# Decoder layer on one core: two PSUM banks in turn for the expert products, the second weight turned later, another order on the scalar engine in the last tiles, the last gelu in two parts

### What does this kernel compute?

```python
# experts: ctx is used as Wg, Wu and Wd alike
g = silu(einsum('bsd,fd->bsf', h, ctx[e])); u = einsum('bsd,fd->bsf', h, ctx[e])
y = einsum('bsf,df->bsd', g * u, ctx[e])          # kept where token's expert == e
# feed-forward
def bitlinear(x, w):                              # x per token to 8 bits, w to -1, 0, 1
    return einsum('bsd,hd->bsh', activation_quant(x), weight_quant(w))
x = x + bitlinear(gelu(bitlinear(layernorm(x), w1)), w2)     # hidden width 2048
```

### What does the change do?

`down(1)`, `down(3)`, `down(5)` and `down(7)` write OUTB, the other early ones QB; up to `down(8)` a product waits only for the `expert_sum` before the last. `output(0)`, the first to use OUTB, waits for the eighth `expert_sum`. The four transposes of `w2_tern` move from iterations 2 to 5 to iterations 6 to 9. On ACT, from iteration 20 on, the two gelu halves stand back to back, and `input_norm`, one tile earlier in the order, and `input_round` stand behind them. For tile 15 the second half's gelu is cut into two parts of 512 columns, each with its own maximum on DVE.

```diff
         def ybank(j):
+            if j < 8 and j % 2:
+                return OUTB[:, :]
             return QB[:, :] if j < PAIRS - 2 else O[:, (j % 2) * 512:(j % 2 + 1) * 512]
...
+        def gelu_parts(t, half):
+            cols = [slice(half * 1024, (half + 1) * 1024)]
+            if t == TILES - 1 and half == 1:
+                cols = [slice(1024, 1536), slice(1536, 2048)]
+            return cols
...
-                if 2 <= j < 6:
-                    a = (j - 2) * 128
+                if 6 <= j < 10:
+                    a = (j - 6) * 128
                     sp.dma_start_transpose(w2t[:, :, a:a + 128], w2_tern[a:a + 128, :]).then_inc(w2t_in, 16)
...
-                elif j >= 1:
-                    pe.wait_ge(x3, j)
+                elif j >= 2:
+                    pe.wait_ge(x3, j - 1 if j <= 8 else j)
...
-                    last.then_inc(hid_ps[half], 1)
+                        if j % 2 or (t == TILES - 1 and half == 1):
+                            last.then_inc(hid_ps[half], 1)
...
                 if t == 0:
                     pe.wait_ge(w2t_in, 64)
+                    pe.wait_ge(x3, 8)
...
-                nc.scalar.activation(H32[t % 2][:, half * 1024:(half + 1) * 1024],
-                                     S[:, half * 1024:(half + 1) * 1024], ACT.Gelu,
-                                     scale=fs1[:, t:t + 1]).then_inc(gelu[half], 1)
+                for i, cols in enumerate(gelu_parts(t, half)):
+                    act.wait_ge(hid_ps[half], t + 1 + i)
+                    nc.scalar.activation(H32[t % 2][:, cols], S[:, cols], ACT.Gelu, scale=fs1[:, t:t + 1]
+                                         ).then_inc(gelu[half], 1)
...
             for j in range(MIX):
-                if tile_at(j, 7) is not None:
+                if j <= DRAIN and tile_at(j, 7) is not None:
                     input_norm(j - 7)
...
-                if tile_at(j, 7) is not None:
+                if j < DRAIN and tile_at(j, 7) is not None:
                     input_round(j - 7)
                 if tile_at(j, 9) is not None:
                     hidden_gelu(j - 9, 1)
+                if j >= DRAIN and tile_at(j, 6) is not None:
+                    input_norm(j - 6)
+                if j >= DRAIN and tile_at(j, 7) is not None:
+                    input_round(j - 7)
...
             def hidden_scale(t):
+                c, q = fst[:, 16 + t % 4:17 + t % 4], fst[:, 14 + t % 2:15 + t % 2]
                 for half in range(2):
...
+                    for i, cols in enumerate(gelu_parts(t, half)):
+                        dve.wait_ge(gelu[half], t + 1 + i)
...
+                        if i:
+                            dve.wait_ge(hid_max, 2 * t + 2)
+                            link(nc.vector.tensor_scalar(fst[:, 12:13], fst[:, 11:12], fst[:, 12:13], EPS, ALU.max,
+                                                         ALU.max))
```

More of the change, by code:

```diff
@@ L987, in hidden_gelu @@
             def hidden_gelu(t, half):
-                act.wait_ge(hid_ps[half], t + 1)
                 if half == 0:
@@ L1379, in hidden_scale @@
             def hidden_scale(t):
+                c, q = fst[:, 16 + t % 4:17 + t % 4], fst[:, 14 + t % 2:15 + t % 2]
                 for half in range(2):
[L1381 to L1390, removed]
+                    for i, cols in enumerate(gelu_parts(t, half)):
+                        dve.wait_ge(gelu[half], t + 1 + i)
+                        if half == 0 and t >= 1:
+                            dve.wait_ge(hid_clip, t)
+                        if i:
+                            dve.wait_ge(hid_max, 2 * t + 2)
+                            link(nc.vector.tensor_scalar(fst[:, 12:13], fst[:, 11:12], fst[:, 12:13], EPS, ALU.max,
+                                                         ALU.max))
+                        a = 24 if i else 11 + half
+                        nc.vector.tensor_reduce(fst[:, a:a + 1], H32[t % 2][:, cols], axis=AX.X, op=ALU.max,
+                                                apply_absolute_value=True).then_inc(hid_max, 1)
+                if t < TILES - 1:
+                    dve.wait_ge(hid_max, 2 * t + 2)
+                    nc.vector.tensor_scalar(c, fst[:, 11:12], fst[:, 12:13], EPS, ALU.max, ALU.max
+                                            ).then_inc(hid_clip, 1)
+                else:
+                    dve.wait_ge(hid_max, 2 * t + 3)
+                    nc.vector.tensor_scalar(c, fst[:, 24:25], fst[:, 12:13], None, ALU.max).then_inc(hid_clip, 1)
                 dve.wait_ge(hid_clip, t + 1)
```

### What does the profiler show before the change?

How to read it: one execution, slowest core, us unless ns; L and a number is a source line. 1 busy time by engine, 2 the same in 40 slices (tenths; PEclk the granted TensorE clock), 3 DMA queues, 4 the chain that set the end, 5 groups by cost and what they waited for, 6 DMA issues and landing times.

```text
span 1004.8 us, 19001 instructions
## 1 busy us (share of the span) xinstructions
PE 921.7 (92%) x6525; PEld 518.5 (52%) x6540; DVE 704.0 (70%) x1549; ACT 616.4 (61%) x1586; POOL 266.7 (27%) x402
## 2 busy tenths in 40 slices
PE   3698799899999999999999999999977889999974
PEld 2255467465566656556666556566433334444431
DVE  5777887767778677778767767778462468777663
ACT  3667667676676766676667566665201269877552
POOL 3322123121332323233233313221240012223221
PEclk9799999999999999999999999999997999999998
DMA  8435464577776653554645444448868967444343
GB/s 235 121 85 107 95 116 86 134 177 173 164 196 170 138 143 95 132 131 107 123 78 131 102 108 112 96 121 176 214 162 158 195 146 168 100 96 95 74 104 84
DMA packets 305630, 131.85 MB, mean 131 GB/s; under 512 B 275264, under 2 KB 279872, under 8 KB 305536
## 3 DMA queue, kind: packets, MB, share of 16 engines
q1 hardware_dynamic: 301616, 117.77, 53.5%
q0 software_dynamic: 3920, 12.86, 3.8%
HBM read 42.76 MB, written 20.99 MB: 63 GB/s over the span
## 4 chain that ended last, share of the span: by engine, by line
PE 59%; DVE 19%; ACT 10%; issue 6%; DMA 4%; POOL 1%; SPq 1%; ACTq 0%; DVEq 0%; POOLq 0%
DVE P L1143 6%; PE S L251 5%; PE S L252 5%; PE S L253 5%; PE QB L251 4%; PE QB L253 4%; PE QB L252 4%; PE S L698 4%; DVE P L1141 3%; PE OUTB L251 3%; PE OUTB L252 3%; PE OUTB L253 3%; PE O L595 3%; PE O L593 3%; PE O L597 3%
## 5 line engine op out<-in xcount | busy, mean ns | idle before, releaser
L593 PE MATMUL O<-V,P 128*128 128x129 f16 x1024 | 180.5, 220 | 11.4 <-DVE OTOK L1154 9.8
L824 ACT ACTIVATE OTOK<-O,rd 128x128 f16<-128x128 f32 x256 | 80.6, 369 | 163.1 <-DVE rd L1148 159.7
L595 PE MATMUL O<-V,P 128*128 128x128 f16 x1024 | 180.6, 222 | 0.0
L597 PE MATMUL O<-V,P 128*128 128x129 f16 x1024 | 180.4, 219 | 0.0
L1141 DVE CAST P<-P 128x1024 bf16<-128x1024 f32 x128 | 88.5, 691 | 115.7 <-ACT P L813 115.6
L1143 DVE TENSOR_TENSOR P<-P 128x1024 f16<-128x1024 f32 x128 | 156.8, 1225 | 4.4
L813 ACT ACTIVATE P<-S,cst 128x1024 f32<-128x1024 f32 x128 | 139.3, 1126 | 12.3 <-PE S L253 11.8
L1478 POOL TENSOR_SCALAR qst<-qs 128x4 f32<-128x4 f32 x64 | 14.0, 219 | 436.1 <-ACT junk L796 436.1
L593 PEld LDWEIGHTS O<-V,P 128*128 128x128 bf16 x1024 | 99.1, 97 | 22.0 <-DVE P L1143 15.6
L251 PE MATMUL S<-XQA,KT 128*128 128x512 f16 x256 | 98.1, 383 | 9.0 <-DMA XQA<-P 8.1
L595 PEld LDWEIGHTS O<-V,P 128*128 128x128 bf16 x1024 | 99.7, 97 | 6.4
(11 more groups left out here) (224 smaller groups left out, 1893.2 us busy)
## 6 DMA issues: line engine op xcount, KB each, us to landing
SIDE<-in_L_ffn_w_dram SPq DMA_DIRECT2D x64, 256.0 KB, 3.1
OTA<-sorted_rows SPq DMA_DIRECT2D x4, 1028.0 KB, 7.4
OTA<-in_L_attn_Wq_dram SPq DMA_DIRECT2D x4, 1024.0 KB, 7.1
SIDE<-in_L_attn_Wout_dram SPq DMA_DIRECT2D x16, 256.0 KB, 3.0
SIDE<-in_ctx_dram SPq DMA_DIRECT2D x16, 256.0 KB, 3.8
ctx_split<-SIDE SPq DMA_DIRECT2D x16, 256.0 KB
ROWB<-in_x_dram SPq DMA_DIRECT2D x16, 256.0 KB, 3.2
w_tern<-SIDE SPq DMA_DIRECT2D x32, 128.0 KB, 3.1
```

The lines of the kernel that those rows point to most:

```text
L593: nc.tensor.matmul(o, ph(g)[:, a:a + P], V[:, b % 2, j, 0:129], start=j == 0, stop=False)
L595: nc.tensor.matmul(o[:, 0:128], ph(g)[:, a:a + P], V[:, b % 2, j, 130:258], start=False, stop=False)
L597: last = nc.tensor.matmul(o, pl(g)[:, a:a + P], V[:, b % 2, j, 0:129], start=False, stop=j == NT - 1)
L824: last = nc.scalar.activation(OTOK[:, g % 2, t * P:(t + 1) * P], o_tile(t), ACT.Copy, scale=rd[:, g % 2, t:t + 1])
```

### How fast was the old version?

| what | value |
|---|---|
| median of three runs | 1002.45 us |
| the profiled execution's own time | 1006.55 us |
| its span, first to last instruction | 1004.8 us |
| mean granted TensorE clock | 0.978 |
| PE busy | 921.7 us (92%) |
| DVE busy | 704.0 us (70%) |
| ACT busy | 616.4 us (61%) |
| SP's hardware queue, share of 16 DMA engines | 53.5% |

### What was expected?

TensorE, 92% busy, leaves two stretches: waits for `expert_sum` to free a bank before 840, the ACT and DVE chain after 940. -6.6 - 6.0 + 0.45 = -12.15 from 1002.45 gives 990.3 us, range 985.5 to 996.5.

### Did it help?

The kernel now needs 1.0% less time.

The changed kernel takes 992.43 us (median of 4 runs, 991.64 to 993.31) against 1001.32 us before on the same chip. The ratio is 0.9897, 95% interval [0.9873, 0.9921]: by it the change is worth 10.3 us, between 7.9 and 12.7, while the two medians lie 8.9 us apart. The prediction said 990.3 us in a range of 985.5 to 996.5. A second measurement of the same kernel gave 0.9911 [0.989, 0.9932], 8.9 us.

What follows compares the result with a forecast made beforehand.

Steps and rivals of the forecast that it cites:

- Early part: Ahead of `output(0)`: the added bank and moved weight transposes start it at 830.1 to 830.4 instead of 836.85, -6.6 us.
- `expert_sum(3)` 5.0 us earlier: On DVE in the early stretch: this sum comes at about 792.8 in place of 797.80.
- the ring: Iterations 6 to 9: loop without PE, expert_sum, tile_stats, POOL, input_norm, silu, gated, expert_sum, keeping steps of about 7.2 us.
- a wait for gelu ahead of `output(0)`: Sign to look for: PE waits 1 to 2 us in all for gelu before `output(0)`, which starts near 830.
- rival 3: Early stretch: PE's gain is whole, 8.4 us, with ACT less binding; 988.5 us, chance 0.07.
- The weight's move at nothing: Iterations 6 to 9: moved transposes cost nothing; cover 3 us at `output(0)`, none to 4 us at `hidden(0)`.
- rival 1: Iterations 6 to 9: transfers collide again four iterations later, costing up to 3.6 us; 993.9 us, chance 0.15.
- rival 4: `output(0)` waits for the weight and starts 12 to 16 us late; +1.5 to +5.5, up to 1008 us, chance 0.04.
- ACT's order: Last tiles: norm and round behind both gelus make four rounding steps of 7.34 us, 29.4 instead of 35.4, -6.0 us.
- Rival 2: Last tiles keep part of their long steps because DVE or POOL is late; gain 3.0 there, 993.3 us, chance 0.10.
- The split: Tile 15's last gelu in two parts: an extra reduce and maximum on DVE, 2.8 in place of 2.35, +0.45 us.
- The sum: Whole kernel: -6.6 - 6.0 + 0.45 = -12.15 us, giving 990.3 us, 1.2% faster, chance 0.64.

Runs made afterwards that it cites:

- ring: Changed kernel with the last gelu whole and, in iterations 7 to 9, input_norm behind gated_high on ACT; ratio 0.9874 to the kernel before.
- late7: Changed kernel with the weight's transposes one iteration later, in 7 to 10; 996.51 us, ratio 0.9939 to the kernel before.
- late: Changed kernel with the weight's transposes two iterations later, in 8 to 11; 1010.59 us, ratio 1.0087 to the kernel before.
- banks: Kernel before with only the two alternating banks, transposes and ACT's order left as they were; ratio 1.0031, 3 us slower.
- weight: Kernel before with only the weight's transposes moved to iterations 6 to 9; ratio 0.9974, 2.6 us faster.
- banks_weight: Kernel before with the two banks and the moved transposes, without ACT's new order or the finer gelu split; ratio 0.9951.
- actorder: Kernel before with only ACT's new order in the last tiles; ratio 0.9949, 5.1 us faster.
- nosplit: Changed kernel with tile 15's second gelu half and its maximum uncut again; ratio 0.9911 to the kernel before.

### Why was the prediction right?

**Early part, -6.6.** Measured -6.84 in this pair of executions. The five traced kernels with this early part have `output(0)` at 50.82 to 51.29, and the two with the one before at 57.04 and 57.78, so anything from 5.8 to 7.0 fits. Each step of the working came at its number: `expert_sum(3)` 5.0 us earlier to the tenth, the ring's steps of 7.2 us, a wait for gelu ahead of `output(0)`. That the ring binds, and not PE, was argued from the earlier trace rows. Ring shows it for the steps behind `expert_sum(4)`, since it moved them and `output(0)` without touching PE, and that is also why rival 3 (PE's whole 8.4) didn't come. For the step from `expert_sum(3)` to `expert_sum(4)` it rests on ACT's two rows above alone, since ring took only 0.2 us off it.

**The weight's move at nothing.** Right for this iteration only. `turn_input(2)` was issued at 815.65 for a forecast of 817, the last transpose behind it at 816.88, it landed near 821.2 for 823 to 827.3, and neither `hidden(0)` nor `output(0)` waited for a DMA: rival 1 and rival 4 stayed away. Late7 and late put the price of one and of two iterations more at 3.8 and 17.1 us at `output(0)`. Rival 4's mechanism is real: late's 16.23 us of waiting for DMA and the lower clock behind it are its two parts. At 794, where the prediction took its clock from, PE itself waited for `expert_sum` and not for DMA. The price of rival 4 rests on what stands ahead in SP's queue rather than on how long SP is held by the weight itself, where the prediction looked.

**What the prediction didn't see.** It priced banks and weight as one term, and read the gain as what the banks give, with the weight as a side cost. Banks alone cost 3 us. Their four waits do go, and 9.0 us of others come, so crediting the banks with PE's 6.0 us of waits was wrong. The weight's move is what makes them pay. By the traces it does so in SP's queue: `turn_gated(3)` goes out 2.35 us earlier in weight, and `turn_input(0)` is issued 29.46 us behind `expert_sum(0)` in banks and 22.24 in banks_weight. With the two always together in this change, the number came out right all the same, and that much of it is luck. The prediction also read the transfer of 8.76 us and the hold of SP for 6.96 us as the weight's doing. In the changed kernel the same transfer takes 8.3 us, and SP is held for 5.34 us by another instruction. What makes them long wasn't tried.

**ACT's order, -6.0.** Measured -6.0, steps of 7.34 as in the last step of the earlier trace rows; actorder shows it alone. Rival 2 didn't come: norm of the late tiles waited 0.17 us for POOL.

**The split, +0.45.** Measured +0.5, and nosplit takes it away again. The parts that the prediction names, 1.18 + 0.68 + 0.68 + 0.21 and twice 0.05, make 2.85, which gives +0.5 rather than +0.45.

**The sum.** -12.15 forecast. The trace has about -12.1 once the 1.1 us at the start are taken off. The timing has -10.3 [-12.7, -7.9], which holds it; the second measurement has -8.9 [-11.0, -6.8], which doesn't. So the terms are right for the pair of executions that was traced, and by the timings their sum is some 2 to 3 us too large. The median of 992.43 is nearer to the prices of rivals 1 and 2 (993.9 and 993.3) than to 990.3, and only the traces tell that neither happened. The profiled execution before took 1006.55 us, above all of the timed runs of its kind shown (999.82 to 1005.9), and we forecast from it less a fixed distance. Why it was longer stays open; 2 us between 990.3 and 992.43 are of that size.

### What carries over to other kernels?

Before you take away a wait, find what the waiting engine needs next and when that comes. If it comes no earlier, other waits come in place of those taken away: here 9.0 us, most of it in one, for 6.0 us, with 1.6 us of slow matmuls behind them. On a queue that keeps its order, a transfer moved past one iteration moves by all that stands ahead of it there: one iteration more cost 3.8 us, two cost 17. Where two engines pass a tile back and forth, put what nobody waits for behind what the other one waits for (four steps of 7.34 in place of up to 9.7), and cut an operation in two only if the engine that does it is the late one.

### What did the runs show of the hardware?

Not every idle time of TensorE brought its lower clock. Behind 6.9 us of idle in banks and 16.2 us in late the granted clock was 0.50 (1.2 GHz), and in banks 15 matmuls took 4.99 us in place of 3.40. Shorter ones did it too: 3.57 us in late7, 2.54 in the kernel before, and in actorder 1.97 us, the same wait of the same code, with 0.50 from 793 to 795. Behind 3.29 us at the very end of the changed kernel 15 such matmuls took 5.09 us, here without cost, since the second half of `output(15)` waits for its own transfer until 980.88 (PE's timeline):

```profile
972.89 5.09 PE L724 MATMUL OUTB<-WOA,KT 128*128 128x512 bf16 x15 [3.29 <-DMA KT<-XHLR]
...
980.88 1.90 PE L724 MATMUL QB<-WOA,V 128*128 128x512 bf16 x8 [1.04 <-DMA V<-OTOK]
```

The waits of 0.97 and 0.39 us ahead of `output(0)` left the matmuls at 1.89 and 1.90 for 8, full speed, and so did 1.83 us in weight (1.00 from 810 to 813). Each of these is one case.

The time that a transpose holds its issuing queue isn't fixed: 1.2 us for `turn_input` at 838.70 in late, 3.45 for the same kind at 808.20 in banks, and 5.89 for `turn_hidden(1)` in late. In all thirteen traces SP is held for 4.8 to 7.2 us once near 780, by the transpose that stands second behind a 1028 KB load. It is the weight's in the kernels that have it there and `turn_rows` in the others, so the hold goes with the place and not with the tile. The 5.89 us in late and 6.16 us in late7 stand right behind such a load as well. Whether the load is the cause wasn't tried.
